# A run of six small phases and a capacity count merged into one phase, with its norm and weight tiles handed to the next stage

## The edit

mid() replaces the six phases and capacity(), and capacity_experts() replaces experts(2); experts() stays as it is for layers 0 and 3. In mid() both halves are in flight in each engine's list, step by step (norms of 0 and 1, splits of 0 and 1, and so on). Both halves' norm of layer 2's feed-forward stays in HH, HL, H2H and H2L, and the next phase reads it there. Four of the eight weight tiles are loaded and split in mid(); the other four at the start of capacity_experts(), and all eight stay in SBUF for the second half. The mask's numbers (once for both halves, 10 instructions in place of 12), the rest of q and k (q_low) and of the weights (W2L) are GpSimd's work. The router of layer 1 (96 columns) is a matmul group apart from the base (256 columns), ahead of it, and the adapter's way back gathers on top of the base in PSUM, so that one addition into XS is left. The count is 16 chained matmuls in one bank. There are no filler matmuls. In capacity_experts() the hidden products rotate over four banks, and the halves gather in two banks each. The Gelu table is fetched at the end of mid() by an activation of one column.

The core of the diff; mid()'s lists are shown in full order, without the helpers that only repeat the old instructions for one half (gating is L1710 to L1736, low_rank_out the addition and the statistics, scored L197 to L1788, score_out L1791 to the statistics, route_first and route L1840 to L1857):

```diff
-        def low_rank(h):
...
-        def score_attention(h):
...
-        def router(h):
...
-        def capacity():
...
+        def mid():
...
                     @block.sync
+                        sp.dma_start(MU[:, :, :], ...).then_inc(sh["mk_in"], 16)
+                        sp.dma_start(MB[:, :, :]..., a["maskB"].broadcast_to([P, B * S])).then_inc(sh["mk_in"], 16)
+                        for n in range(PRE2):
+                            sp.dma_start(W2R[:, n, :], a["ffn2"][n][:, 0:512]).then_inc(sh["w_in"], 16)
                     @block.gpsimd
+                        def q_low(h):
+                            for r in range(2):
+                                g.wait_ge(s[h]["q_hi"], r + 1)
+                                g.tensor_tensor(QL[h][:, r, :], QR[h][:, r, :], QH[h][:, r, :].bitcast(F32),
+                                                ALU.subtract).then_inc(s[h]["q_lo"], 1)
+                        g.wait_ge(sh["mk_in"], 32)
+                        g.tensor_scalar(MF[:, :, :], MU[:, :, :], -1.0e38, None, ALU.mult).then_inc(sh["mkf"], 1)
+                        g.tensor_scalar(MG[:, :, :], MB[:, :, :], -1.0e38, None, ALU.mult).then_inc(sh["mkg"], 1)
+                        q_low(0)
...
+                        for t in range(NT):
+                            g.tensor_tensor(XNS[:, t, :], MF[:, t % 2, :], MG[:, t // 2, :], ALU.add).then_inc(sh["mk"], 1)
+                        q_low(1)
+                        for n in range(PRE2):
+                            g.wait_ge(sh["w_hi"], n + 1)
+                            g.tensor_tensor(W2L[:, n, :], W2R[:, n, :], W2H[:, n, :].bitcast(F32), ALU.subtract).then_inc(sh["w_lo"], 1)
+                        for i in range(2):
+                            for h in range(HALVES):
+                                stats_gpsimd(g, s[h], h, i)
                     @block.tensor
+                        def lora(h):
+                            for t in range(TT):
+                                pe.wait_ge(s[h]["ga"], t + 1)
+                                m = pe.transpose(PS[0:LR, MT[h], t * P:t * P + P], M[h][:, t, :], ident)
+                            m.then_inc(s[h]["mt"], 1)
+                            if h:
+                                scores(0)
+                            wh, wl = weight("l1b")
+                            pe.wait_ge(s[h]["m_lo"], 1)
+                            for t in range(TT):
+                                mm3(pe, PS[:, BASE[h] + t // 2, ...], (MHI[h]..., MLO[h]...),
+                                    (wh[0:LR], wl[0:LR]), False, True, skip=True).then_inc(s[h]["lora"], 1)
...
+                        for h in range(HALVES):
+                            for r in range(2):
+                                mm3(pe, PS[:, QP[h] + r, :], weight("qk2", 2, r), (CTHS[:, h, :], CTLS[:, h, :])).then_inc(s[h]["qp"], 1)
+                        transposes(0, s[0]["n1"], s[0]["t1_done"], TR[0])
+                        pe.wait_ge(s[0]["q_raw"], 2)
+                        transposes(1, s[1]["n1"], s[1]["t1_done"], TR[1])
+                        pe.wait_ge(s[0]["t1_lo"], KC)
+                        pe.wait_ge(s[1]["q_raw"], 2)
+                        mid_router(0)
+                        pe.wait_ge(s[1]["t1_lo"], KC)
+                        mid_router(1)
+                        base(0)
+                        base(1)
+                        lora(0)
+                        lora(1)
+                        scores(1)
+                        for h in range(HALVES):
+                            transposes(h, s[h]["n3"], s[h]["t3_done"], BASE[h])
+                        for h in range(HALVES):
+                            logits(h)
...
+                        pe.matmul(cum, trib[:, :], OH[:, :, :], start=True, stop=False, skip_group_check=True)
+                        for d in range(1, NT):
+                            pe.matmul(cum[:, d:NT, :], onesb[:, :], OH[:, 0:NT - d, :], start=False, stop=False, skip_group_check=True)
+                        for t in range(NT):
+                            m = pe.matmul(cum[:, :, NE:2 * NE], onesb[:, :], OH[:, t, 0:NE].unsqueeze(1).broadcast_to([P, NT, NE]),
+                                          start=False, stop=t == NT - 1, skip_group_check=True)
                     @block.scalar
+                        for h in range(HALVES):
+                            for r in range(2):
+                                act.wait_ge(s[h]["qp"], r + 1)
+                                act.activation(QR[h][:, r, :], PS[:, QP[h] + r, :], ACT.Identity, bias=...).then_inc(s[h]["q_raw"], 1)
+                        for h in range(HALVES):
+                            split_hi(h, s[h]["t1_done"], s[h]["t1_hi"], TR[h])
...
+                                act.activation(QH[h][:, r, :], QR[h][:, r, :], ACT.Copy).then_inc(s[h]["q_hi"], 1)
...
+                        for n in range(PRE2):
+                            act.wait_ge(sh["w_in"], 16 * PRE2)
+                            act.activation(W2H[:, n, :], W2R[:, n, :], ACT.Copy).then_inc(sh["w_hi"], 1)
+                        for h in range(HALVES):
+                            act.wait_ge(s[h]["mt"], 1)
+                            act.wait_ge(sh["mk"], NT)
+                            act.activation(MHI[h], PS[0:LR, MT[h], :], ACT.Copy).then_inc(s[h]["m_hi"], 1)
...
+                        act.activation(junk[:, 0:1], ones1[:, 0:1], ACT.Gelu).then_inc(sh["pre"], 1)
                     @block.vector
+                        for h in range(HALVES):
+                            norm(h, s[h]["n1"])
+                        for h in range(HALVES):
+                            split_lo(h, s[h]["t1_hi"], s[h]["t1_lo"], TR[h])
+                        for h in range(HALVES):
+                            gating(h)
+                        for h in range(HALVES):
+                            v.wait_ge(s[h]["m_hi"], 1)
+                            v.tensor_tensor(MLO[h], PS[0:LR, MT[h], :], MHI[h].bitcast(F32), ALU.subtract).then_inc(s[h]["m_lo"], 1)
+                        for h in range(HALVES):
+                            low_rank_out(h)
+                        for h in range(HALVES):
+                            scored(h)
+                        for h in range(HALVES):
+                            score_out(h)
+                        for h in range(HALVES):
+                            v.wait_ge(s[h]["ln_rstd"], 2)
+                            norm(h, s[h]["n3"])
+                        for h in range(HALVES):
+                            split_lo(h, s[h]["t3_hi"], s[h]["t3_lo"], BASE[h])
+                        for h in range(HALVES):
+                            route_first(h)
+                        for h in range(HALVES):
+                            route(h)
+                        v.wait_ge(sh["cum"], 1)
...
+        def capacity_experts():
...
+                        for n in range(PRE2, T2):
+                            sp.dma_start(W3R[:, n - PRE2, :], a["ffn2"][n][:, 0:512]).then_inc(s["w_in"], 16)
...
+                        def hidden(n):
+                            h, i = divmod(n, T2)
+                            if h == 0 and i >= PRE2:
+                                pe.wait_ge(s["w_lo"], i - PRE2 + 1)
+                            if n >= 4:
+                                pe.wait_ge(s["ag"], n - 3)
...
+                        def weights(n):
+                            act.wait_ge(s["w_in"], 16 * (T2 - PRE2))
+                            act.activation(W3H[:, n, :], W3R[:, n, :], ACT.Copy).then_inc(s["w_hi"], 1)
+                        for n in range(NV):
+                            act.wait_ge(s["gu"], n + 1)
...
+                            act.activation(A[:, n % 3, :], PS[:, n % 4, :], ACT.Gelu, bias=...).then_inc(s["ag"], 1)
...
+                            act.activation(AHI[:, n % 3, :], A[:, n % 3, :], ACT.Copy).then_inc(s["a_hi"], 1)
+                            if n < T2 - PRE2:
+                                weights(n)
```

More of the change, by code:

```diff
@@ L120, in build, with twin @@
         PS = whole.enter_context(nc.psum_tensor("PS", [P, 8, 512], F32))
+        def twin(raw, name, shape, stack=whole):
+            with ExitStack() as once:
+                one = tensor(raw, shape, F32, once)
+            return one, tensor(name, shape, F32R, stack)
         def const(name):
@@ new lines, in scores @@
+                        def scores(h):
+                            pe.wait_ge(s[h]["q_lo"], 2)
+                            for t in range(TT):
+                                j = t // 2
+                                m = mm3(pe, PS[:, SC[h] + t // 2, (t % 2) * S:(t % 2 + 1) * S], pair(QH[h], QL[h], slice(None), 0, slice(t * P, t * P + P)),
+                                        pair(QH[h], QL[h], slice(None), 1, slice(j * S, j * S + S)))
+                            m.then_inc(s[h]["sc"], 1)
@@ new lines, in _ @@
+                        bias(0)
+                        for n in range(NV):
```

(24 more changed lines are left out.)

487 lines of the change are left out of this document (266 added, 221 removed).

## The computation

```python
# layer 1, feed-forward: low rank adapter with its own routing
logits = sigmoid(xf @ router_W.T);  logits = repeat(logits, 2) + biases
top_v, top_i = top_k(logits, 8);    gating = sparse(top) / sum * 8
out = xf @ base_W.T + 2 * ((xf @ A.T) * gating @ B.T)          # A: 64 x 256
# layer 2, attention: the layer norm of x multiplies the scores
scores = (ctx @ Wq.T + bq) @ (ctx @ Wk.T + bk).T * 64**-0.5 * norm(x)
out = softmax(where(mask, -inf, scores))
# layer 2, feed-forward: two of 8 experts per token, at most 64 tokens per expert
probs = softmax(norm(x) @ router_w.T);  top_p, top_i = top_k(probs, 2)
pos = cumsum(onehot(first choices of all tokens, then second choices)) - 1
keep = pos < 64
h = gelu(norm(x) @ w1.T + b1) @ w2.T + b2                      # w1: 1024 x 256, the same for all experts
out = sum over the two choices of keep * prob * h
```

## Baseline

| | |
|---|---|
| median of 3 runs | 1381.2 us (1380.44 to 1385.21) |
| the profiled execution: its time, its span | 1380.92 us, 1379.1 us |
| TensorE busy | 1133.1 us, 82% of the span |
| VectorE, ScalarE, GpSimd busy | 783.2, 597.3, 241.3 us |
| mean granted TensorE clock | 0.915 |
| the first six phases and capacity() | from 863.7 to 983.8 us |
| experts(2) | from 983.8 to 1052.9 us |

### Its profile

How to read it: one execution, slowest core, us unless ns; L and a number is a source line. 1 busy time by engine, 2 the same in 40 slices (tenths; PEclk the granted TensorE clock), 3 DMA queues, 4 the chain that set the end, 5 groups by cost and what they waited for, 6 DMA issues and landing times. The chain is left out here.

```text
span 1379.1 us, 19438 instructions
## 1 busy us (share of the span) xinstructions
PE 1133.1 (82%) x7064; PEld 954.1 (69%) x7064; DVE 783.2 (57%) x1966; ACT 597.3 (43%) x1032; POOL 241.3 (17%) x261
## 2 busy tenths in 40 slices
PE   6968998788897899896996998442588979979888
PEld 3636776577586788785895897341376867868776
DVE  2358777575664654444764674646554756564544
ACT  3337777265373444342441442111254736524433
POOL 2200000140411223430000000000133204023332
PEclk9999999999998999898999999755589989979999
DMA  9300000000001223220000000000130000022222
GB/s 344 114 2 2 3 2 1 1 1 1 1 1 35 87 80 95 80 81 1 1 1 1 1 1 1 4 5 0 48 96 11 1 1 1 1 76 85 82 93 72
DMA packets 19406, 52.17 MB, mean 38 GB/s; under 512 B 3504, under 2 KB 5808, under 8 KB 19184
## 3 DMA queue, kind: packets, MB, share of 16 engines
q1 hardware_dynamic: 19312, 50.93, 11.6%
HBM read 49.74 MB, written 1.05 MB: 37 GB/s over the span
## 5 line engine op out<-in xcount | busy, mean ns | idle before, releaser
L1105 POOL TENSOR_TENSOR p_WML<-p_raw,p_WMH 128x768 fp32r<-128x768 f32 (+1 forms) x78 | 135.3, 1738 | 257.1 <-ACT p_WMH L1207 251.5
L1265 ACT ACTIVATE p_AHI<-p_A 128x512 fp32r<-128x512 f32 x78 | 49.1, 629 | 174.6 <-DVE p_A L1406 174.5
L190 POOL TENSOR_SCALAR rstds<-mvs 128x4 f32<-128x4 f32 x16 | 3.7, 231 | 629.1 <-DVE mvs L185 377.6
L1406 DVE TENSOR_TENSOR p_A<-p_A,PS 128x512 f32<-128x512 f32 x62 | 42.6, 688 | 105.6 <-PE PS L1161 105.2
L1410 DVE TENSOR_TENSOR p_ALO<-p_A,p_AHI 128x512 fp32r<-128x512 f32 x78 | 61.8, 793 | 69.8 <-ACT p_AHI L1265 67.6
L79 PE MATMUL PS<-p_WMH,p_AHI 128*128 128x256 f32 x312 | 89.6, 287 | 13.5 <-DVE XS L1376 10.2
L878 PE MATMUL PS<-p_V,p_PTS 128*128 128x128 f32 x768 | 95.6, 275 | 0.0
L878 PEld LDWEIGHTS PS<-p_V,p_PTS 128*128 128x128 f32 x768 | 91.0, 193 | 0.0
L81 PE MATMUL PS<-p_WMH,p_ALO 128*128 128x256 f32 x312 | 88.7, 284 | 0.0
L80 PE MATMUL PS<-p_WML,p_AHI 128*128 128x256 f32 x312 | 88.6, 284 | 0.0
L940 ACT ACTIVATE p_E<-p_E 128x768 f32<-128x768 f32 x64 | 54.1, 846 | 70.9 <-DVE p_E L1006 70.9
(11 more groups left out here) (369 smaller groups left out, 3190.4 us busy)
## 6 DMA issues: line engine op xcount, KB each, us to landing
p_raw<-in_moe SPq DMA_DIRECT2D x62, 448.0 KB, 3.3
p_fr<-in_fold SPq DMA_DIRECT2D x16, 512.0 KB, 4.0
p_raw<-in_ffn SPq DMA_DIRECT2D x16, 320.0 KB, 2.9
p_raw<-in_wpack SPq DMA_DIRECT2D x8, 416.0 KB, 7.8
CP<-in_consts SPq DMA_DIRECT2D x1, 1725.0 KB, 12.3
XS<-in_x SPq DMA_DIRECT2D x1, 1024.0 KB, 15.2
out<-XS SPq DMA_DIRECT2D x8, 128.0 KB, 2.7
p_ctr<-in_ctxT SPq DMA_DIRECT2D x1, 512.0 KB, 15.8
```

What stands on the lines that cost most here:

```text
L1105: g.tensor_tensor(WML[:, n % RING, :], raw[:, n % RAW, 0:SEL], WMH[:, n % RING, 0:SEL].bitcast(F32), ALU.subtract).then_inc(s["w_lo"], 1)
```

## Measured

Faster: a run takes 4.2% less time than it did.

The changed kernel takes 1326.35 us (median of 4 runs, 1323.46 to 1330.31) against 1383.2 us before (1380.44 to 1389.86, 4 runs beside it): ratio 0.9584, 95% interval 0.9538 to 0.963. Faster by 57 us. The forecast was 1333, its range 1322 to 1345. The profiled execution took 1323.46 us with a span of 1321.4.

What follows compares the result with a forecast made beforehand. The phases were taken as bound by latency, one half at a time, the expert stage by TensorE with holes at both ends. Gains of 30.7 and 17.0, together 47.7, bring 1380.9 to 1333.2 us, said as 1333; range 1322 to 1345.

Steps and rivals of the forecast that it cites:

- The main claim: Six phases and capacity() are a latency-bound chain through one half at a time; merging them gains 30.7 us.
- The lock: In mid()'s gating, GpSimd instructions hold up VectorE operations with two SBUF inputs: 7.5 us, bounds 0 and 13.2.
- The page's rule: The tensor_scalars that begin and end each gating may wait for GpSimd as well: sum 1334 in place of 1333.
- GpSimd hardly in the way: Rival, gating: VectorE's waits fall into GpSimd's gaps, 7.5 us less, way back less cold (1.2): 1324.5; chance 0.15.
- Step 1: mid() up to the gating: 10.4 us before, q and k products +2.3, router matmuls -1.1, splits +0.4: 12.0 us.
- Step 4: Adapter's way back in mid(), queued behind gating(1), TensorE's clock down after a hole of some 9 us: 5.8 us.
- Step 9: 48 logits matmuls in mid() at 214 ns each: 10.3 us; at clock 1.0 they would take 5.2.
- the clock rises: Rival, last transposes and logits in mid(): TensorE's clock rises, 5.1 us less, 1328; chance 0.13.
- Step 11: Count in mid(): 16 matmuls between 54 and 214 ns, taken at 214 (3.4 us), small operations 1.3: 4.7 us.
- Weights in the stage: Start of capacity_experts(): four more weight tiles land in 6 us, costing nothing; 15.2 us would cost 8.6.
- The rival of 1342: Rival, expert stage: it waits for its weights, 8.6 us more, or for its ring of activations; chance 0.15.
- The hole: Expert stage, before down(8): TensorE's wait goes because the halves have their own banks; no separate size given.

Runs made afterwards that it cites:

- first route early: Changed kernel, but VectorE does all of the first half's route before it takes the second half's logits; 1324.24 us, ratio 0.9557, phase 79.3 us.
- way back early: Changed kernel with MLO(0) inside the second gating, scores(0) behind lora(0), half 0's additions ahead of MLO(1); 1326.05 us, ratio 0.9584, phase 82.0 us.

## Review

### Why the prediction was right

By its own steps, in us, from the rows of after:

| step | predicted | measured |
|---|---|---|
| 1 until the gating | 12.0 | 10.7 |
| 2 and 3 two gatings with the lock | 19.2 | 18.4 |
| 4 adapter's way back | 5.8 | 5.8 |
| 5 two low_rank_out | 6.5 | 6.3 |
| 6 two scored | 8.9 | 8.8 |
| 7 two score_out | 7.9 | 7.7 |
| 8 root to logits(0) | 4.5 | 4.4 |
| 9 logits | 10.3 | 8.3 |
| 10 routes | 8.0 | 7.8 |
| 11 count | 4.7 | 2.3 |
| barrier | 1.6 | 1.6 |
| stage to its last power | 52.1 | 51.1 |

- **The main claim held**: before, the phase was a chain through one half at a time. Forecast were gains of 30.7 us in the phase and 17.0 in the stage; 38.0 and 18.0 came. The experiment with one half at a time gives the size of the overlap alone (27.5 of the 38.0).
- **The lock** was right in kind and size: 18.4 - 11.7 = 6.7 against 7.5, and 6.0 when it is taken away. What it touched differs a little: LB +4.0, the two operations on LM +1.5, and the tensor_scalars +1.3: the one that begins the first gating took 0.97 in place of 0.23, the one near its end 0.47 in place of 0.17, and the one that begins the second gating 0.49 in place of 0.23. Together that is 6.8. The page's rule, that a tensor_scalar in a 2-port mode can wait too (the Trainium skill, "SBUF — State Buffer", section "Who interferes with whom"), agrees with these three; the one near the end of the second gating (0.17, at 892.13) had no GpSimd instruction beside it, as the weight rests end at 889.01. The rival "GpSimd hardly in the way" would have had the gating at 12 us.
- **Step 1** was 1.3 us too long. The second half's q and k products cost 1.6 us, not 2.3 (all twelve took 4.3, from 864.08 to the transposes at 868.35), the router's 24 took the 2.8 said, and the second splits add nothing.
- **Step 4** came out at its 5.8, though TensorE was idle for 5.97 us ahead of the adapter's products, not some 9; the clock was at 0.50 there, as taken.
- **Step 9 failed half way**: the text took the clock to be 0.50 throughout, as in the router before. It is 0.65 in the mean; half 0's logits start every 112 ns at clock 1.00 for the most part (the text took half of 214, 107), half 1's every 214. The rival "the clock rises" was half right, and the range counted it so. Repeated: 8.1 us in the same kernel again, and 10.4 in the three that brought half 1's gating or way back forward. So this term is a switch of 2.2 us. What throws it stays open: in "first route early" and "way back early" TensorE idles for the same 16.44 us ahead of the transposes, and the clock rises in one and not in the other. In both profiled executions of the changed kernel it rose.
- **Step 11 was mis-sized by its bound**: I took the 214 ns of a float32 product for bfloat16. The rows show 16 of them in 1.1 us, at the lower bound of 54: a start every 56 ns in the mean, and for those of 64 columns every 53 ns at clock 0.50 (six steps from 942.80 to 943.11). A sentence on a page had it: in the Trainium skill, "TensorE: Matmul & The Clock Gate", section "Back-to-back issue gap", the cold gap is columns / 1.2 ns, 53 ns for 64; the trace agrees, with its 53.
- **Weights in the stage** landed in time: ScalarE waited 1.34 us for them, until 5.6 us into the stage (taken: 6), and TensorE saw none of it. The rival of 1342 needed 15.
- **The hole** went, as said, but not for the reason given alone: own banks are worth 1.0 us of hole in the new stage, and the second hole, 2.5 us, was GpSimd's order. That the resident weights do the rest is read from the lists; no run isolates it.
- **Not predicted**: 2.1 us in the phases behind. Their arithmetic is the same; the clock over the last phase is 0.96 against 0.94. In six of the seven further runs with both halves abreast and the new stage, the last phase took 161.3 to 161.9 us, as after (161.3); in the seventh, "way back early", 164.2; before, 162.9. The mean clock alone does not decide it: the changed kernel again took 161.3 us at 0.94. What does stays open.

Together: -7.3 in the phase, -1.0 in the stage and -2.1 behind make the span 10 us shorter than the forecast implied, and the median 6.7 lower, since the profiled execution was the quickest of its four.

### What to carry to other kernels

When no engine is full, put independent work of the other half into every engine's list step by step: here it paid 27.5 us, nearly three times the six barriers of 1.6 (9.6). Before moving small elementwise work to an idle GpSimd, count VectorE's operations with two SBUF inputs beside it: the price here was 6 us of the gating (3.8 of the phase), about one GpSimd instruction per operation. And mends on such a chain need not add: each list has an order, a mend that is good alone can park an engine in front of work that another mend made late, and TensorE's clock can take back what was gained ahead of it.

### What the runs showed that was not expected

- TensorE's clock falls while it issues product on product of 8 columns: to 0.65 and 0.66 in the mean of a stretch that is 98% busy, to 0.50 throughout where it wasn't up at its start. Fillers ahead did not change it.
- GpSimd turns uint8 into float32 at 1.52 us for 512 columns and 2.78 for 1024; VectorE takes 0.43 and 0.69 for the same two instructions.
- The additions of the expert bias took 1.67 us for four at the start of the stage, and 3.76 for the four of half 1 beside GpSimd's weight rests, without cost, as VectorE isn't what the stage waits for:

```profile
956.08 3.76 DVE L2065 SCALAR_TENSOR_TENSOR XS<-CP,COEF,XS 128x256 f32<-128x256 f32 x4
```
